# Linear attention: queries added inside TensorE's transposes, a table load moved, second half's columns ahead of the first projection

## The edit

VectorE no longer adds the queries. `ao` holds only the scaled products; PE transposes the two tiles of `ao` and then the two tiles of `qn` onto the same open accumulator columns, so that the sum forms there. The four pairs use accumulators 4, 5, 6 and 4 again where they used 4, 5, 4 and 5. The columns of the second half's first pair are formed ahead of the first half's projection, and three warm-keeping multiplications stay in one of two places. ACT loads the sigmoid's table ahead of the first half's column copies, not behind them.

```diff
+        def columns_bank(h, k):
+            return bank[((4, 5), (6, 4))[h][k]]
...
             def attention_columns(h):
                 for k in range(BPH):
-                    evac(pair(aoT[h], k), pair(bank[4 + k], k), aoT_mm, h * BPH + k + 1, aoT_ready)
-
+                    evac(pair(aoT[h], k), pair(columns_bank(h, k), k), aoT_mm, h * BPH + k + 1, aoT_ready)
+
+            act.activation(table_load[:, 0:1], row[0:1, 0:1], ACT.Sigmoid)
             attention_columns(0)
-            act.activation(table_load[:, 0:1], row[0:1, 0:1], ACT.Sigmoid)
             attention_columns(1)
...
                 for t in range(k * TPB, (k + 1) * TPB):
-                    n = step(dve.tensor_tensor(by_head(ao[h])[:, t * HEADS:(t + 1) * HEADS, :],
...
-            def add_q(h, k, n):
-
-                dve.wait_ge(dve_step, n)
-                dve.wait_ge(qn_ready, h * BPH + k + 1)
-                dve.tensor_tensor(pair(ao[h], k), pair(ao[h], k), pair(qn[h], k), ALU.add).then_inc(ao_ready, 1)
+                    last = dve.tensor_tensor(by_head(ao[h])[:, t * HEADS:(t + 1) * HEADS, :],
...
+                last.then_inc(ao_ready, 1)
 
             def attended(h):
-                sums_inverted(h, 0)
-                n = attention(h, 0)
-                sums_inverted(h, 1)
-                add_q(h, 0, n)
-                add_q(h, 1, attention(h, 1))
+                for k in range(BPH):
+                    sums_inverted(h, k)
+                    attention(h, k)
...
+            def attended_columns(h, k):
+
+                pair_tiles = range(k * TPB, (k + 1) * TPB)
+                pe.wait_ge(ao_ready, h * BPH + k + 1)
+                for t in pair_tiles:
+                    mm(columns_bank(h, k)[:, t * D:(t + 1) * D], ao[h][:, t * D:(t + 1) * D], ident[:, :],
+                       start=t % TPB == 0, stop=False, is_transpose=True)
+                pe.wait_ge(qn_ready, h * BPH + k + 1)
+                for t in pair_tiles:
+                    last = mm(columns_bank(h, k)[:, t * D:(t + 1) * D], qn[h][:, t * D:(t + 1) * D], ident[:, :],
+                              start=False, stop=t % TPB == TPB - 1, is_transpose=True)
+                last.then_inc(aoT_mm, 1)
...
-            for h in range(HALVES):
-                for k in range(BPH):
-                    pe.wait_ge(ao_ready, h * BPH + k + 1)
-                    for t in range(k * TPB, (k + 1) * TPB):
-                        last = pe.transpose(bank[4 + k][:, t * D:(t + 1) * D], ao[h][:, t * D:(t + 1) * D], ident[:, :])
-                    last.then_inc(aoT_mm, 1)
-                keep_warm(0, 3)
+            def projection(h):
                 pe.wait_ge(wpc_ready, 1)
...
                 last.then_inc(proj_mm, 1)
+
+            attended_columns(0, 0)
+            attended_columns(0, 1)
+            attended_columns(1, 0)
+            projection(0)
+            attended_columns(1, 1)
+            keep_warm(0, 3)
+            projection(1)
```

More of the change, by code:

```diff
@@ L1119, in attention @@
                 for t in range(k * TPB, (k + 1) * TPB):
-                    n = step(dve.tensor_tensor(by_head(ao[h])[:, t * HEADS:(t + 1) * HEADS, :],
[L1121 to L1124, removed]
-            def add_q(h, k, n):
-                dve.wait_ge(dve_step, n)
-                dve.wait_ge(qn_ready, h * BPH + k + 1)
-                dve.tensor_tensor(pair(ao[h], k), pair(ao[h], k), pair(qn[h], k), ALU.add).then_inc(ao_ready, 1)
-            def attended(h):
-                sums_inverted(h, 0)
-                n = attention(h, 0)
-                sums_inverted(h, 1)
-                add_q(h, 0, n)
-                add_q(h, 1, attention(h, 1))
+                    last = dve.tensor_tensor(by_head(ao[h])[:, t * HEADS:(t + 1) * HEADS, :],
+                                             nd(h, k)[:, t % TPB, 0:NUM].rearrange("p (a c) -> p a c", c=HD),
+                                             inv[h][:, t, 0, :].unsqueeze(2).broadcast_to([128, HEADS, HD]),
+                                             ALU.mult)
+                last.then_inc(ao_ready, 1)
+            def attended(h):
+                for k in range(BPH):
+                    sums_inverted(h, k)
+                    attention(h, k)
             def row_sizes(h):
```

## What the kernel has to compute

```python
q = softmax(heads(x @ Wq.T + bq)); k = softmax(heads(y @ Wk.T + bk)); v = heads(y @ Wv.T + bv)
D_inv = 1.0 / sum(q * sum(k))
kv = einsum('bhnd,bhne->bhde', k, v)
out = q + einsum('bhnd,bhde->bhne', q, kv) * D_inv
attended = out @ Wp.T + bp
x = x + tanh(g_xattn[1]) * attended
```

## Where the time went without the edit

| what | value |
|---|---|
| median of 3 runs | 135.95 us (135.36 to 136.85) |
| span of the profiled execution | 134.3 us |
| busy PE, DVE, ACT, POOL | 114.5, 113.3, 82.3, 37.9 us |
| 83 to 90 us: busy PE, DVE, ACT, POOL | 5.91, 5.87, 3.69, 3.42 us of 7.00 |
| table load of ACT ahead of the sigmoid, at 87.43 us | 1.28 us |
| TensorE's granted clock, 83 to 110 us, and 110 to 125 us | 1.00 and 0.66 of full speed |

### Profiler output for the unedited kernel

How to read it: one execution, slowest core, us unless ns; L and a number is a source line. 1 busy time by engine, 2 the same in 40 slices (tenths; PEclk the granted TensorE clock), 3 DMA queues, 4 the chain that set the end, 5 groups by cost and what they waited for, 6 DMA issues and landing times.

```text
span 134.3 us, 1973 instructions
## 1 busy us (share of the span) xinstructions
PE 114.5 (85%) x592; PEld 82.9 (62%) x592; DVE 113.3 (84%) x330; ACT 82.3 (61%) x161; POOL 37.9 (28%) x58
## 2 busy tenths in 40 slices
PE   6999989999999999999999998975999930058990
PEld 4777867467566788888665677764888500045670
DVE  5788989699938999999958598888788999798972
ACT  3345295817765667888647025376758999990830
POOL 2007501240349920039600272545011030100000
PEclk9999999999999999999999999999999996558999
DMA  4998000000239723222000000000000000000004
GB/s 123 252 408 359 19 0 0 0 0 5 78 119 321 287 95 97 67 96 95 9 5 0 0 0 2 0 5 0 2 0 0 0 2 0 0 0 0 5 0 156
DMA packets 4413, 8.76 MB, mean 65 GB/s; under 512 B 417, under 2 KB 1825, under 8 KB 4146
## 3 DMA queue, kind: packets, MB, share of 16 engines
q1 hardware_dynamic: 4400, 8.63, 18.5%
q10 hardware_dynamic: 2, 0.00, 0.0%
HBM read 8.07 MB, written 0.56 MB: 64 GB/s over the span
## 4 chain that ended last, share of the span: by engine, by line
PE 55%; DVE 23%; issue 9%; ACT 6%; POOL 4%; DVEq 0%; POOLq 0%; ACTq 0%
PE bank L1494 8%; PE bank L1443 6%; PE bank L1445 6%; PE bank L1448 5%; PE bank L1474 4%; PE bank L1325 4%; DVE amax_u L1189 3%; DVE amax_g L1189 3%; PE bank L1351 2%; PE bank L1345 2%; PE bank L1346 2%; PE bank L1682 2%; PE bank L1331 2%; DVE hidden L1234 2%; DVE nx L1239 2%
## 5 line engine op out<-in xcount | busy, mean ns | idle before, releaser
L1325 PE MATMUL bank<-zero 128*128 128x256 f16 x114 | 17.7, 308 | 12.0 <-ACT ng L726 10.2
L577 ACT ACTIVATE hidden<-bank 128x512 f32<-128x512 f32 x32 | 18.4, 592 | 12.6 <-PE bank L1448 11.4
L1325 PEld LDWEIGHTS bank<-zero 128*128 128x128 f16 x114 | 12.2, 110 | 15.8 <-ACT ng L726 11.0
L1443 PE MATMUL bank<-xhi,we_hi 128*128 128x512 f32 x32 | 17.0, 533 | 0.0
L1018 DVE TENSOR_TENSOR hidden<-hidden,q_exp 128x512 f32<-128x512 f32 x12 | 10.2, 873 | 3.1 <-DMA q_exp<-gates 2.9
L1445 PE MATMUL bank<-xhi,we_lo 128*128 128x512 f32 x32 | 12.6, 395 | 0.0
L425 POOL TENSOR_TENSOR rstd<-var,neg_half 128x4 f32<-128x4 f32 x7 | 7.1, 1014 | 18.6 <-DVE var L782 18.6
L1448 PE MATMUL bank<-xlo,we_hi 128*128 128x512 f32 x32 | 12.0, 395 | 0.0
L1494 PE MATMUL bank<-hidden,wexp 128*128 128x512 f32 x24 | 11.9, 592 | 0.0
L438 POOL TENSOR_TENSOR we_lo<-wexp,we_hi 128x256 fp32r<-128x256 f32 (+1 forms) x8 | 8.0, 1007 | 11.9 <-DVE gate L953 8.6
L473 POOL TENSOR_TENSOR wT_lo<-wT,wT_hi 128x384 fp32r<-128x384 f32 x3 | 6.8, 2292 | 11.6 <-ACT wT L601 11.6
(11 more groups left out here) (282 smaller groups left out, 295.8 us busy)
## 6 DMA issues: line engine op xcount, KB each, us to landing
wexp<-in_experts SPq DMA_DIRECT2D x2, 1024.0 KB, 8.5
q_exp<-gates SPq DMA_DIRECT2D x6, 256.0 KB, 3.3
q_soft<-gates SPq DMA_DIRECT2D x6, 256.0 KB, 3.2
wq<-in_lpbq SPq DMA_DIRECT2D x1, 576.0 KB, 10.5
stream<-in_x SPq DMA_DIRECT2D x2, 256.0 KB, 4.3
xn<-gates SPq DMA_DIRECT2D x1, 512.0 KB, 6.5
x<-gates SPq DMA_DIRECT2D x1, 512.0 KB, 7.3
pa<-in_packa SPq DMA_DIRECT2D x1, 325.5 KB, 3.1
```

Source lines behind the costliest of these rows:

```text
L577: act.activation(ge[p % NB][:, :], bank[4 + p % NB][:, :], ACT.Gelu).then_inc(gelu_done, 1)
L1325: mm(bank[b][:, 0:256], zero16[:, 0:128], zero16[:, 0:256], start=True, stop=True)
L1443: mm(out_, w_hi[e][:, k], half(xhi, h), start=True, stop=False)
```

## Measured

About level: a run takes 0.45% less time than it did.

The changed kernel takes 135.56 us (median of 22 runs, 134.94 to 136.27), the kernel before 136.09 us in the same comparison (22 runs, 135.36 to 137.02). The ratio is 0.9955 with a 95% interval of 0.9938 to 0.9971: it is 0.5 us faster by the medians and 0.6 us by the ratio (0.0045 of 136.09), and the interval leaves 0.4 to 0.8 us (0.0029 and 0.0062 of 136.09).

What follows compares the result with a forecast made beforehand. VectorE, waiting for GpSimd, bounds the stage before, TensorE after; 0.3 to 0.4 us earlier first statistics and 0.15 for the second half were summed to about -0.25 us, giving 135.7 us, range 134.8 to 136.5.

Steps and rivals of the forecast that it cites:

- What bounded the stage before: Attention stage before the change: VectorE bounds it, its last query add waiting for GpSimd's scaled queries and ending at 89.50 us.
- more than a microsecond earlier: Ahead of the first half's statistics: without the four adds (0.43 us each) and waits, VectorE is free that much earlier.
- The work moves to TensorE, which then sets the end: Same stage after the change: TensorE, busy with the second half's products until about 86.28 us, sets its end.
- The sum on TensorE: TensorE up to the first projection's end: 86.28 + 1.62 (twelve transposing passes) + 1.13 (projection) = 89.03 us.
- the 0.54: TensorE's transposes: four passes hold the engine for 0.54 us, from 86.28 to the next start at 86.82.
- The second half's part: Second projection: ends near 89.03 + 0.54 + 0.40 + 1.13 = 91.10 us against statistics at 91.25; 0.15 us gained.
- The table load: ScalarE, ahead of the column copies: the moved load falls in time in which ScalarE waits; no size given.
- The order of the columns: TensorE's list: twelve transposing passes ahead of the first projection, then four more, three warm-keepers and the second projection.
- The time: Whole kernel: 135.7 us, about -0.25 us; chances 0.13 faster by over 1%, 0.78 within 1%, 0.09 slower by over 1%.
- The strongest way to the other side: TensorE: adding passes do not pack (0.71 us per four), copies exposed; second projection ends at 91.87, 0.6 us later, 136.6 us.

## Looking back

### Why the prediction was right, and where it was off

**The main cause.** Before the change VectorE stood still twice, 0.7 us in total, for the scaled queries that GpSimd makes, and the first half's statistics stood behind these waits on VectorE. One run left the four adds on VectorE but let them read the unscaled exponentials, which lay ready, so that only the waits fell away. Its statistics started 3.57 us after the second half's products on TensorE; in the kernel before it was 4.29 us, in the changed kernel 3.66. So taking away the waits alone gives 0.72 us, as much as the whole change gives (0.63). In the changed kernel TensorE waits for the scaled queries instead, and its chain has only 0.08 us of idle time ahead of the first projection.

**What bounded the stage before** (VectorE, waiting for GpSimd): right, by the same run. The prediction put the cost in the adds, with 0.43 us each, and in the waits ahead of some; the waits alone account for all that arrived. Taking away the adds themselves frees VectorE by about as much again: in the changed kernel it is free 2.90 us after the second half's products start, against 3.57 us with the adds kept and the waits taken away and 4.29 before, so the forecast "more than a microsecond earlier" held. But TensorE's longer list takes that part back: with the adds moved and nothing else changed the statistics start after 3.49 us.

**The work moves to TensorE, which then sets the end**: right. VectorE idles 0.76 us ahead of the statistics after the change, and leaving the adding passes out of the changed kernel starts the statistics 0.34 us sooner.

**The sum on TensorE**: the step that was off. The prediction took 0.54 us for four transposes, and so 1.62 us for the twelve ahead of the first projection, and 1.13 us for the projection. That projection was to end 89.03 - 85.12 = 3.91 us after the second half's products start; it ended after 89.27 - 85.64 = 3.63. The start of the transposes was right (1.16 us after the products by forecast, 1.17 measured). The twelve took 88.20 - 86.81 = 1.39 us and the projection 1.06.

The mis-sized term is mainly the 0.54. In the kernel before the four transposes were two pairs, and the second pair had to wait for VectorE's second add (start, us, instructions):

```profile
86.06 0.43 DVE L1130 TENSOR_TENSOR hidden<-hidden,q_soft 128x256 f32<-128x256 f32 x1 [0.34 <-POOL q_soft L496]
86.55 0.33 PE L1615 MATMUL bank<-ident,hidden 128*128 128x128 f32 x1
```

The add ran until 86.49 (86.06 + 0.43). The first pair had started at 86.28 and the second started at 86.55, 0.27 us later and not 0.22. Where nothing held them up, as in the run with the waits taken away, four such passes held the engine from 85.73 to 86.17, 0.44 us. So 0.10 of the 0.54 us was an effect of the wait, and it was counted three times.

**The second half's part**: off as well. The prediction had 0.15 us for the second half and 0.3 to 0.4 for the first, and took about 0.25 as the sum. The second half's statistics came 0.82 us sooner, since there too the terms were too long: from one start to the next the first projection held the engine for 0.90 us, the four passes behind it 0.43 and the warm-keepers 0.33, against 1.13, 0.54 and 0.40 in the forecast. But that sets nothing. The chain behind runs over the first half's statistics alone; putting the table load back delayed the second half's by 0.40 us and moved the last VectorE instruction by 0.01. So what the first half gains, 0.63 us, reaches the end whole (0.62).

**The table load**: right. Putting it back left the time as it was, 0.9954 of before against 0.9955.

**The order of the columns**: its four passes stood in the sum of twelve, but what the stage would be without them ahead of the projection was not asked. With the order alone undone the statistics start 0.17 us sooner in the profile; the measured times, 0.9938 of before against 0.9955, do not tell the two apart.

**The time**: forecast 135.7 us, 0.25 less than before, measured 135.56, 0.53 less. The direction and the path held, and the gain was about double the forecast one; 0.25 lies outside the interval of 0.4 to 0.8. The strongest way to the other side, passes that do not pack, did not happen: a pair of passes starts 0.22 us after the pair ahead of it, adding or not.

### What to carry to other kernels

When an engine waits in the middle of its list for a side product of a slower one, try moving the consumer to an engine whose list comes to it later. What that saved here was the wait; what the moved operation itself took counts only as far as the new engine's list leaves room for it. Before a pace is taken from neighbouring starts in a trace, look whether the second of them was waiting for something: here 0.10 us in a distance of 0.54 came from a wait and was counted three times, in a forecast gain of 0.3 to 0.4 us for that half. And when a change has several parts, try each alone: one of these three carried the gain, one was worth nothing, and one gave 0.17 us of it back in the profile.

### What the hardware showed that was not expected

Less work on TensorE went with a longer profiled run: with the adding passes left out of the changed kernel TensorE idled 2.01 us behind the second projection and its warm-keepers, where the changed kernel idled 1.79, and then had a granted clock of 0.51 from 94.6 to 97.6 us where the changed kernel had 1.00. Four warm-keeping passes took 1.06 us there against 0.60. That the idle time caused the fall is not shown: with the adds left on VectorE and only the order and the table load changed, TensorE idled 1.96 us at the same place and kept 1.00. The Trainium skill has two levels for this clock, 1.2 and 2.4 GHz, on the page "TensorE: Matmul & The Clock Gate", section "What's actually happening"; 0.51 and 1.00 of full speed are these two. The changed kernel did not fall to the lower level in this stretch of its profiled run.

A low mean clock alone says little: with the adds kept on VectorE and the waits taken away, the profiled run had 0.949 over all, and the low clock lay between 110 and 126 us (0.58 there, against 0.68 in the kernel before), where VectorE was busy for 14.18 of the 16 us. Its 134.87 us was the second shortest of ten runs. With the adding passes left out the mean was 0.949 too, the clock fell at the feed-forward's start, and the run was the longest of its ten (136.54 us).
